# A macaron block on one core: one ring of three PSUM banks for six products, one semaphore per reader, and a new order on every engine

**Profiler page.** The page is one execution under the profiler, slowest core; times in us unless marked ns, Lnnn a source line. Parts: engine busy times, 40 slices in busy tenths (PEclk is TensorE's granted clock), DMA queues, the critical chain, the costliest instruction groups (busy, mean ns, idle before and its releaser), DMA issues.

```text
span 2372.8 us, 45698 instructions
## 1 busy us (share of the span) xinstructions
PE 2049.9 (86%) x12746; PEld 1184.7 (50%) x12746; DVE 2135.3 (90%) x3961; ACT 1752.3 (74%) x4475; POOL 831.4 (35%) x759
## 2 busy tenths in 40 slices
PE   2578998989899898989989899998999988899976
PEld 1244555555555455555555555555555545555543
DVE  5668999999899999989999999998989989999965
ACT  2477887877788787778778777877777877787752
POOL 3233333343233334324334333433433333343321
PEclk6799999999999999999999999999999999999987
DMA  1234444455454445445445444454545444454532
GB/s 55 52 74 80 97 88 99 94 98 102 91 97 87 100 92 99 96 90 99 91 90 100 93 96 96 86 104 83 105 89 98 95 87 98 88 103 97 90 68 61
DMA packets 741595, 214.23 MB, mean 90 GB/s; under 512 B 706464, under 2 KB 741152, under 8 KB 741408
## 3 DMA queue, kind: packets, MB, share of 16 engines
q1 hardware_dynamic: 741408, 212.54, 45.2%
HBM read 19.53 MB, written 16.78 MB: 15 GB/s over the span
## 4 chain that ended last, share of the span: by engine, by line
issue 60%; POOL 15%; DVE 10%; ACT 10%; PE 3%; DMA 1%; POOLq 1%; DVEq 0%; ACTq 0%; SPq 0%
POOL tile_area L612 6%; POOL x_later L618 3%; POOL f_rstd L589 2%; POOL a_rstd L564 1%; ACT a_xs L755 1%; DVE tile_area L1009 1%; ACT xs_hi L793 1%; ACT a_xs L774 1%; PE out_ps L1259 1%; PE gu_ps L1205 1%; DVE f_t L1018 1%; DVE tile_area L1111 1%; ACT L908 1%; ACT L762 1%; ACT f_xn L785 1%
## 5 line engine op out<-in xcount | busy, mean ns | idle before, releaser
L1205 PE MATMUL gu_ps<-wgu_hi,xT 128*128 128x512 f16 (+1 forms) x3072 | 929.4, 364 | 87.1 <-ACT tile_area L908 41.6
L612 POOL TENSOR_TENSOR tile_area<-tile_area,h_rs 128x704 f32<-128x704 f32 x256 | 381.9, 1492 | 1229.9 <-DVE h_rs L1060 1229.9
L1205 PE MATMUL gu_ps<-wgu_lo,xT 128*128 128x512 f16 (+1 forms) x1536 | 559.2, 364 | 0.0
L1205 PEld LDWEIGHTS gu_ps<-wgu_hi,xT 128*128 128x128 f16 x3072 | 302.5, 98 | 423.4 <-ACT tile_area L908 52.5
L1259 PE MATMUL out_ps<-wd_hi,hT 128*128 128x256 f16 x1536 | 370.2, 283 | 86.8 <-DMA hT<-h_dq 45.0
L1259 PE MATMUL out_ps<-wd_lo,hT 128*128 128x256 f16 (+1 forms) x1536 | 384.4, 284 | 0.0
L1111 DVE SCALAR_TENSOR_TENSOR tile_area<-gu_ps,gu_unit,tile_area 128x704 f32<-128x704 f32 x256 | 237.6, 928 | 53.9 <-PE gu_ps L1205 28.6
L717 ACT ACTIVATE h_y<-tile_area 128x704 bf16<-128x704 f32 x256 | 200.9, 785 | 79.5 <-POOL tile_area L612 78.1
L908 ACT ACTIVATE tile_area<-gu_ps,gu_unit 128x704 f32<-128x704 f32 x256 | 213.6, 834 | 50.8 <-PE gu_ps L1205 50.3
L1124 DVE TENSOR_REDUCE h_am<-tile_area 128x44 f32<-128x704 f32 x256 | 226.3, 884 | 6.7
L1009 DVE SCALAR_TENSOR_TENSOR tile_area<-h_y,tile_area 128x704 f32<-128x704 bf16 x256 | 226.7, 885 | 2.8 <-ACT h_y L717 2.5
(11 more groups left out here) (170 smaller groups left out, 4007.2 us busy)
## 6 DMA issues: line engine op xcount, KB each, us to landing
x<-in_L_attn_x SPq DMA_DIRECT2D x32, 512.0 KB, 4.0
out<-x_later SPq DMA_DIRECT2D x32, 512.0 KB, 3.6
hT<-h_dq SPq DMA_TRANSPOSE x256, 3.6
pT<-p SPq DMA_TRANSPOSE x128, 3.1
xT<-f_dq SPq DMA_TRANSPOSE x64, 4.3
w_raw<-in_L_ffn_w_down SPq DMA_DIRECT2D x1, 704.0 KB, 7.5
w_raw<-in_L_ffn_w_gate SPq DMA_DIRECT2D x1, 640.0 KB, 4.6
w_raw<-in_L_ffn_w_up SPq DMA_DIRECT2D x1, 640.0 KB, 5.7
```

The source lines that it names most:

```text
L612: g.tensor_tensor(blocks(h_xq[:, n % 2, :], FB), blocks(hid[:, n % 2, :], FB), per_block(h_rs[:, n % 2, 0:FB], FB), ALU.mult).then_inc(xq_ ...
L1205: ins = t_.matmul(dst, x, y, start=(i == 0), stop=(i == len(todo) - 1))
```

**Timings so far.**

| | before |
|---|---|
| median time, three runs | 2368.0 us (2363.9 to 2368.68) |
| span of the profiled execution | 2372.8 us |
| TensorE matmul busy | 2049.9 us (86%) |
| VectorE (DVE) busy | 2135.3 us (90%) |
| ScalarE (ACT) busy | 1752.3 us (74%) |
| GpSimd (POOL) busy | 831.4 us (35%) |
| mean granted TensorE clock | 0.947 of full speed |

**Reference program.**

```python
def fp4_linear(x, w):                     # both operands quantized in blocks of 16
    xq, wq = fp4_quant_dequant(x), fp4_quant_dequant(w)
    return einsum('bsk,nk->bsn', xq, wq)
def ffn(x):                               # 256 -> 704 -> 256
    h = silu(fp4_linear(x, w_gate)) * fp4_linear(x, w_up)
    return fp4_linear(h, w_down)
def attn(x):                              # 512 tokens, one head of 256
    a = softmax((x @ Wq.T + bq) @ (x @ Wk.T + bk).T / 16) + eye
    return (a - mean(a, -1)) @ x
x = x + 0.5 * ffn(layernorm(x))           # x: 32 sequences x 512 tokens x 256
x = x + attn(layernorm(x))
x = x + 0.5 * ffn(layernorm(x))
```

**Patch.** The single bank `tr_a` and the ring of two become one ring of three banks, used in a fixed turn by query products (`att0`, `att1`), projection half 0, down, token sum and projection half 1. Each reader gets a semaphore of its own. Every engine's list of work is written anew, with other ages; the pipeline runs one step longer (`LAST_IT`), and the loop covers 13 pairs of steps where it covered 14. The part of the last down term with 64 rows becomes one of 128 rows. The first slots are spread anew among the weight preparation.

```diff
-FIRST_IT, LAST_IT = -1, SEQS + 2
-LOOP_FROM, LOOP_TO = 3, SEQS - 1
+FIRST_IT, LAST_IT = -1, SEQS + 3
+LOOP_FROM, LOOP_TO = 4, SEQS - 2
...
-A_TURNS = (("q1", "afront", 5), ("sum", "afront", 6), ("q0", "afront", 4))
-OUT_TURNS = (("down", "tile", 5), ("att0", "query", 6), ("att1", "query", 7))
-AGES = 8
+OUT_TURNS = (("att0", "query", 9), ("att1", "query", 9), ("q0", "afront", 7), ("down", "tile", 7), ("sum", "afront", 9), ("q1", "afront", 7))
+OUT_BANKS = 3
+AGES = 10
...
-        tr_a = pb("tr_a", [P, 512])
         sc_ps = pb("sc_ps", [P, 2, 512])
-        out_ps = pb("out_ps", [P, 2, 512])
+        out_ps = pb("out_ps", [P, OUT_BANKS, 512])
...
-        out_added = sig("out_added", TPP + 2 * QPP)
+        out_full = sig("out_full", TPP + 2 * QPP + 3 * SPP)
+        down_added = sig("down_added", TPP)
+        att0_added = sig("att0_added", QPP)
+        att1_added = sig("att1_added", QPP)
+        q0_copied = sig("q0_copied", SPP)
+        q1_copied = sig("q1_copied", SPP)
+        sum_copied = sig("sum_copied", SPP)
+        reader_done = dict(down=down_added, att0=att0_added, att1=att1_added, q0=q0_copied, q1=q1_copied, sum=sum_copied)
...
+        def read(turn, pair):
+            name, item = info["turns"][turn]
+            done = reader_done[name]
+            return done.sem, done.at(item + 1, pair)
...
-                    if pair is not None or turn_down[n] >= 2:
-                        pe.wait_ge(out_added.sem, out_added.at(turn_down[n] - 1, pair))
+                    if pair is not None or turn_down[n] >= OUT_BANKS:
+                        pe.wait_ge(*read(turn_down[n] - OUT_BANKS, pair))
-                    terms += [(hT[:, n % 2, FULL, :], wd_hi[:, FULL, :]), (hT[0:REST, n % 2, FULL, :], wd_lo[0:REST, FULL, :])]
+                    terms += [(hT[:, n % 2, FULL, :], wd_hi[:, FULL, :]), (hT[:, n % 2, FULL, :], wd_lo[:, FULL, :])]
```

The lists of VectorE and TensorE, shortened to what each entry does (the number is the age):

```diff
 VectorE
-f_dq hi, lo (4); down addition (5); largest h_am (2); qT_lo (5); x2 addition 1 (7); p lo 1 (5);
-h_t, h_sl (3); f_t (3); h_q (3); f_q (3); h_s (2); h_dq hi (3); s_rsum (4); f_sl (3); h_rs (2);
-x2 addition 0 (6); f_am (2); h_dq lo (3); f_s (2); s_nmax (3); f_rs (2); s_mneg, s_bias (3);
-hid (1); p lo 0 (4); h_am (1)
+f_q (3); h_am (1); f_dq lo (3); p lo 0, 1 (4); f_dq hi (3); qT_lo 0 (4); s_nmax (3);
+largest h_am (1); h_t (2); qT_lo 1 (4); s_mneg (3); h_s (1); h_q (2); s_bias (3); h_sl (2);
+h_dq hi (2); h_rs (1); h_dq lo (2); f_am (1); x2 addition 1 (5); f_s (1); x2 addition 0 (5);
+f_rs (1); hid (0); s_rsum (3); down addition (3); f_t, f_sl (2)
 TensorE
-scores 1 (4); gate-up cut 2 (2); projection 1 (5); down (5); att0 (6); att1 (7); token sum (6);
-gate-up cuts 0, 1 (1); rho (5); scores 0 (3); projection 0 (4)
+gate-up cut 1 (4); att0, att1 (9); gate-up cut 2 (4); projection 0 (7); down (7); scores 0 (6);
+rho (7); token sum (9); scores 1 (6); projection 1 (7); gate-up cut 0 (3)
```

More of the change, by code:

```diff
@@ L83, in __init__ @@
         self.afront = [None] * AGES
+        self.load = [None] * AGES
+        self.store = [None] * AGES
 def schedule():
     slots = []
-    count = dict(tile=0, query=0, front=0, afront=0)
+    count = dict(tile=0, query=0, front=0, afront=0, load=1, store=0)
     info = {"tile": [], "front": []}
@@ L115, in schedule @@
                 start(s, "afront")
+            if j == 0 and 1 <= it + 1 < SEQS:
+                start(s, "load")
+            if j == 0 and 0 <= it - 3 < SEQS:
+                start(s, "store")
             slots.append(s)
@@ L121, in schedule @@
             s.front[k], s.afront[k] = past.get("front"), past.get("afront")
[L122 to L131, removed]
+            s.load[k], s.store[k] = past.get("load"), past.get("store")
+    info["turns"] = []
+    for name, _, _ in OUT_TURNS:
+        info[name] = {}
+    for s in slots:
+        items = dict(tile=s.tile, query=s.query, front=s.front, afront=s.afront)
+        for name, what, age in OUT_TURNS:
+            if items[what][age] is not None:
+                info[name][items[what][age]] = len(info["turns"])
+                info["turns"].append((name, items[what][age]))
     return slots, info
@@ L507, in emit @@
             def emit(s, pair):
-                if s.j == 0 and 1 <= s.it + 1 < SEQS:
-                    b = s.it + 1
+                if s.store[7] is not None:
+                    b = s.store[7]
+                    last = [n for n, (ffn, seq, t) in enumerate(info['tile']) if (ffn, seq, t) == (2, b, TILES - 1)][0]
+                    at = b if pair is None else pair * 2 + b
+                    sp.wait_ge(down_added.sem, down_added.at(last + 1, pair))
+                    sp.dma_start(out_view[at] if pair is None else out_view[bass.ds(at, 1)].rearrange('s p t d -> (s p) t d'),
+                            x3[:, b % 2, :, :]).then_inc(stored[b % 2].sem, 16)
@@ L514, in emit @@
[L514 to L522, removed]
+                        last = [n for n, (ffn, seq, t) in enumerate(info['tile']) if (ffn, seq, t) == (1, b - 2, TILES - 1)][0]
@@ L535, in emit @@
                         sp.sem_inc(sp_passed.sem, 1)
[L536 to L547, removed]
+                    sp.dma_start_transpose(xT[:, f % 2, :, :, :, :].rearrange('p h t c k -> p (h t c) k'), f_dq[:, :,
+                            :].rearrange('p h d -> p (h d)')).then_inc(xT_in[f % 2].sem, 16)
             walk(sp, slots, emit)
@@ L602, in emit @@
[L602 to L608, removed]
+                        pool.wait_ge(f_t_done.sem, f_t_done.at(f, pair))
@@ L609, in emit @@
+                    g.tensor_tensor(blocks(f_xq[:, :], XB), blocks(f_xn[:, :], XB), per_block(f_rs[:, :], XB),
+                            ALU.mult).then_inc(f_xq_done.sem, 1)
+                if s.tile[4] is not None:
+                    n = s.tile[4]
                     pool.wait_ge(rs_done.sem, rs_done.at(n + 1, pair))
@@ new lines, in emit @@
+                if s.tile[6] is not None:
+                    n = s.tile[6]
+                    act.wait_ge(xq_done.sem, xq_done.at(n + 1, pair))
+                    if pair is not None or n >= 2:
+                        act.wait_ge(q_done.sem, q_done.at(n - 1, pair))
+                    a_.activation(h_y[:, n % 2, :], h_xq[:, n % 2, :], ACT.Abs, scale=LIFT).then_inc(lifted.sem, 1)
+                    act.wait_ge(unit_done.sem, unit_done.at(n + 1, pair))
+                    a_.activation(h_sh[:, n % 2, :, :], twice(h_s[:, n % 2, 0:FB], FB), ACT.Copy, scale=h_unit[:,
+                            n % 2:n % 2 + 1]).then_inc(sh_done.sem, 1)
@@ new lines, in emit @@
+                if s.afront[3] is not None:
+                    b = s.afront[3]
+                    last = [n for n, x in enumerate(info['tile']) if x == (1, b, 1)][0]
+                    act.wait_ge(down_added.sem, down_added.at(last + 1, pair))
+                    if pair is not None or b >= 1:
+                        act.wait_ge(a_nm_done.sem, a_nm_done.at(2 * b - 1, pair))
+                    for t in (0, 1):
+                        a_.activation(a_scrap1[:, t, :], x1[:, b % 2, t, :], ACT.Copy, accum_out=a_sum[:,
+                                t:t + 1]).then_inc(a_sum_done.sem, 1)
@@ new lines, in emit @@
+                if s.tile[2] is not None:
+                    n = s.tile[2]
+                    dve.wait_ge(lifted.sem, lifted.at(n + 1, pair))
+                    v.scalar_tensor_tensor(out=h_t[:, n % 2, :], in0=h_y[:, n % 2, :], scalar=ROUND_MIN, in1=h_xq[:, n % 2, :],
+                            op0=ALU.max, op1=ALU.add).then_inc(t_done.sem, 1)
+                if s.afront[4] is not None:
+                    b = s.afront[4]
+                    dve.wait_ge(q_hi_done.sem, q_hi_done.at(DC * b + 2, pair))
+                    v.tensor_tensor(qT_lo[:, 1, :], qT[:, 1, :], qT_hi[:, 1, :], ALU.subtract).then_inc(ql_done.sem, 1)
@@ new lines, in emit @@
+                if s.query[3] is not None:
+                    a = s.query[3]
+                    half = a % QPS
+                    dve.wait_ge(nmax_done.sem, nmax_done.at(a + 1, pair))
+                    dve.wait_ge(rho_done.sem, rho_done.at(a // QPS + 1, pair))
+                    v.scalar_tensor_tensor(out=s_mneg[:, :], in0=s_nmax[:, :], scalar=score_unit[:, :], in1=rho[:,
+                            2 * half:2 * half + 2], op0=ALU.mult, op1=ALU.subtract).then_inc(mneg_done.sem, 1)
+                if s.tile[1] is not None:
+                    n = s.tile[1]
+                    dve.wait_ge(hm_done.sem, hm_done.at(n + 1, pair))
+                    if pair is not None or n >= 2:
+                        dve.wait_ge(sigma_done.sem, sigma_done.at(n - 1, pair))
+                    v.tensor_scalar(h_s[:, n % 2, :], h_am[:, n % 2, :], 1.0 / 6.0, SMALL, ALU.mult,
+                            ALU.max).then_inc(s_done.sem, 1)
@@ new lines, in emit @@
+                if s.tile[2] is not None:
+                    n = s.tile[2]
+                    dve.wait_ge(t_done.sem, t_done.at(n + 1, pair))
```

(136 more changed lines are left out.)

935 lines of the change are left out of this document (400 added, 535 removed).

**After the run.** New time over old: 0.9532, so faster.

| | before | after |
|---|---|---|
| median time | 2365.95 us (2360.9 to 2368.68) | 2254.97 us (2250.78 to 2256.9) |
| ratio to before, 95% interval | | 0.9532 (0.9505 to 0.9559) |
| span of the profiled execution | 2372.8 us | 2255.1 us |
| TensorE matmul busy | 2049.9 us (86%) | 1949.3 us (86%) |
| VectorE busy | 2135.3 us (90%) | 2014.4 us (89%) |

A forecast was written before the change was run, and what follows sets the result against it. VectorE was taken to set the pace, busy 94.6% between 300 and 1000 us. Shorter product 57 us plus third bank and semaphores 17, less 14 for the deeper pipeline, gave 60 off 2368: 2308 us, range 2250 to 2385.

The forecast's parts named there:

- The shorter product: Second product into h_dq, directly behind the reciprocal, starts before GpSimd's h_xq and costs 0.52 us; 57 of 86 us excess return.
- That the change can only pay on VectorE, by shorter instructions or shorter waits: Between 300 and 1000 us VectorE is busy 94.6%, TensorE 90%, ScalarE 78%, so only VectorE's time can pay.
- The third bank: With exact semaphores it lets TensorE run further ahead; half of s_nmax's 34 us wait for scores goes, 17 us.
- The pause at the loop's turn: VectorE's pause of 39.3 us before f_dq, 3 us in each turn of the loop, stays.
- The deeper pipeline: One sequence step more means more thinly filled work at the ends, a cost of 14 us.
- The rival: Common ring: down products wait behind ScalarE's copies, 1 us TensorE stall in 32 steps, about 2400 us; slower: chance 0.24.

**Why the prediction was right in direction and half in size.**

60 us were forecast and 111 came.

**The main cause.** VectorE sets the pace, and its time per tile in the steady stretch fell from 8.70 to 8.17 us. Nearly all of that is busy time, 8.18 to 7.67 us; its idle time stayed at 0.5 us a tile. Of the 0.51 us, 0.40 are the second product into h_dq, which no longer meets GpSimd's work (858 to 460 ns in the mean); the rest, 0.11 us, goes with instructions of VectorE that no longer stand directly behind the one whose result they read: with hid (gate times up) and h_am (its block maxima), and with s_nmax, s_mneg and s_bias (a query's score maxima and what is made of them), put next to each other again the busy time rose by 0.16 us a tile. The forecast had no term for that, and none for ScalarE's order. What makes it count is that the new lists and the third bank kept the idle time from rising by as much, and for that they are needed together. With the products shortened alone, in the old kernel, the ratio was 0.995 or 0.996; with the ring of three alone it was 1.009; with ring, short products and, in one slot of a sequence, an earlier silu, still on the old lists, 0.987; with the new lists on the old division of the banks 0.993; all together 0.953. Taken out of the new kernel one at a time, the third bank is worth 0.040, the silu ahead of the exponentials 0.066, the space between dependent instructions 0.043 and the product ahead of the x2 addition 0.019. These sum to more than the gain, so they aren't shares of it: the first three, undone, raise VectorE's idle time by 0.35, 0.66 and 0.29 us a tile.

**The shorter product: right mechanism, wrong size.** The forecast was that VectorE is kept out while GpSimd runs, and that two thirds of the excess, 57 us, would go. All of it went and more: the 256 products took 213 us in all before and 118 us after, 95 us less of VectorE's time. No long product is left, since GpSimd's xs_lo (the low part of attention's tokens) now runs right behind h_xq and away from the products, and a product that meets nothing takes 460 ns, not the 522 ns of the first product that the excess was taken from. This is the term that was mis-sized: 95 us came off VectorE's work for 57 forecast. What came off the run is another figure: 10 us with the product moved alone in the old kernel, and 45 us lost when the x2 addition (a query's product added to the tokens) was put back between reciprocal and product in the new one.

**That the change can only pay on VectorE, by shorter instructions or shorter waits, held, but not the step behind it,** that time taken from VectorE's instructions is time taken from the run. In the old kernel that step is false: with all long products gone VectorE's busy time fell by 0.35 us a tile, its idle time rose by 0.24 and the run gained 0.4%. A long product of 2.33 us had stood in the shadow of ScalarE's silu, which came last in ScalarE's list; once the product took 0.46 us, the next step waited 2.38 us for that silu. A share of 94.6% busy hid a second limit of nearly the same length. So the direction came partly by luck: the shorter product, the largest term of the forecast, gains 0.4 to 0.5% by itself, and ScalarE's order, which the forecast left out, costs more when it is undone (0.066) than the whole gain.

**The third bank: the wrong wait was counted, and it was worth far more.** The forecast gave 17 us to the third bank and the separate semaphores, half of VectorE's wait for the scores before s_nmax. That wait did go (27.4 to 1.4 us), but the bank isn't what took it: it was 0.0 us with the product moved alone on the old banks, 33.3 us with the ring of three and its semaphores alone, and 0.1 us with the new lists on the old division of the banks. What the bank is worth shows elsewhere. With two banks and one under the new lists the ratio was 0.993, 0.040 more than with three, or some 94 us: a down product waited 72.2 us in all for the bank of the x2 addition, and VectorE 73.9 us for the down product. Under the old lists the same third bank gained nothing, so its price could not be read from a wait in the old trace.

**The pause at the loop's turn stayed,** as forecast, some 3 us each time (37.0 us in 12 turns for 39.3 in 13). A second one joined it: ScalarE's own pause (39.1 us in 12 turns) stands some 35 us ahead of VectorE's in each turn, and VectorE waits it out before p (the low part of the attention weights), 39.7 us. That took back more than the shorter wait for the scores had given (3.3 us a turn against 2.0).

**The deeper pipeline: 14 us were put for the ends.** The steady stretch alone would have given 132 us; the profiled executions differ by 117.7 us and the medians by 111. So 15 to 21 us may have gone into the ends, near what was put; no run isolates it.

**The rival,** that a common ring makes TensorE and then VectorE wait in fixed turn and the kernel slower, fits the ring alone on the old lists, which cost 0.9%; VectorE waited 33.3 us in 1700 for the scores there, 25.3 us before, but that the fixed turn is what did it wasn't shown. Under the new lists the kernel was faster, and the rival didn't come about.

TensorE's granted clock rose from 0.97 to 1.00 (1.00 is the 2.4 GHz level) in the steady stretch; what that gave was not isolated, but it was 1.00 as well with the x2 addition put between, at a ratio of 0.972. Not tried by themselves: the last down term with 128 rows, the new spread of the first slots, and the orders of SyncE.

**What to carry to other kernels.**

Divide the busy and the idle time of the engine that sets the pace by the units of work done, and follow both: a change that cuts the busy time and raises the idle time by as much has met the next engine, and that engine's list must be changed in the same step. Where two engines keep each other out, as VectorE and GpSimd did here, put the short instruction ahead of the event that starts the long one; and on the engine that sets the pace put something independent between an instruction and its reader. Test a new order by undoing one place at a time as well as by doing one place alone, since parts that pay nothing alone may each be worth most of the gain together.

**What the runs showed of the hardware.**

Who comes first, GpSimd or VectorE, decides who waits. The product of two f16 operands took 0.46 us where it started ahead of GpSimd and 1.73 us where GpSimd was ahead by 0.03 us, ending 0.37 us after it. In the trace of before 119 second products started while h_xq or xs_lo ran, and every one of them ended 0.38 to 0.46 us after that GpSimd instruction; 58 of them, behind f_am, met only about the last tenth of a us of it and took 0.52 us. GpSimd loses little: in the same trace h_xq took 1.54 us in the median where the product had started first, and 1.39 us where it hadn't. The Trainium skill, "SBUF — State Buffer", section "Who interferes with whom", says that a VectorE instruction with two SBUF inputs contends with a GpSimd instruction that reads SBUF, that the port pair which they share is an exclusive lock, and that the order of issue decides who blocks; the 119 products agree with it.

At each turn of the loop VectorE stood still for 3.1 us and ScalarE for 3.3 us in the mean, with nothing that the profile shows to wait for, and at different moments (ScalarE at 1059 us and VectorE at 1095 us in one turn of 131 us), so that the two pauses add up in the kernel after (its waits):

```profile
DVE p L1005 <- ACT p L694: 39.7, 12, 3.4
ACT h_sigma L687 <- issue: 39.1, 12, 3.3
...
DVE h_am L989 <- issue: 37.0, 12, 3.4
```

The Trainium skill, "Runtime: NRT & Kernel Launch", section "Instruction fetch mechanics", says that a taken branch to code outside the window that was fetched ahead must wait for a fetch; the 12 pauses of a loop that turns back 12 times (13 pairs of steps) fit that, and no run here takes the loop away to show it.

A VectorE instruction that reads the result of the one just ahead of it starts later than one that doesn't. Behind hid, from 300 to 2000 us, the start came 0.97 us after hid's in the median where h_am, its reader, stood next, and 0.86 us after it in the kernel after, where an instruction that doesn't read hid stands there.
